# Experts of a mixture layer as twenty jobs of equal shape, with rows scattered to their tokens

## Chip, cores and metric

The kernel runs on one core of one Trainium2 chip. The metric is the time of one execution in microseconds of the device. Below, TensorE is PE in the profile (PEld its weight loads), VectorE is DVE, ScalarE is ACT, GpSimd is POOL and SyncE, which only issues transfers, is SP.

## What is computed

Two images of 256 channels and 32x32 pixels go through a deformable attention block with an MLP, then a linear attention over 2048 tokens of 256 elements, then a mixture of 16 experts with a fixed capacity. The change touches the last of these alone. The reference for it:

```python
logits = xf @ switch_w.T + switch_b              # 2048 tokens, 16 experts
probs = softmax(logits)
route_probs, routes = max(probs), argmax(probs)
pos = cumsum(one_hot(routes))[token, route] - 1  # place in the expert's queue
capacity = int(1.2 * N / E)                      # 153
keep = pos < capacity
buf = zeros((E, capacity, D)).at[routes, pos].set(xf)
y = einsum('ecd,efd->ecf', buf, expert_w) + expert_b[:, None, :]
gathered = y[routes, minimum(pos, capacity - 1)]
out = where(keep, gathered, xf) * route_probs
t = t + out                                      # xf is the layer norm of t
```

A token beyond its expert's capacity passes as its own normalised row. All of it is in float32.

## The kernel before

The program is a row of stages, each a block of five instruction streams (one per engine) with a barrier between blocks. The order in each stream is written out by hand, and semaphores order the streams among each other. The names of the code are used below.

**The stages ahead.** A first block makes the queries, keys and the table for the bias network. A second, long one (to about 870 us) runs the bias network for 16 image-head pairs; near its end SP fills the DRAM tensor `expert_in` with zeros from the tile `zeros`, five transfers at L776, and waits for them (L777) before the block ends. The third block holds the MLP and, behind it, the linear attention in `LA_STEPS` steps with the routing. There ScalarE writes the normalised tokens `xf` (L1535), VectorE works out for each token its expert, its place and the row of `expert_in` (`idx_u[:, 0]`, L1714), and POOL scatters `xf` to these rows, sixteen indirect transfers of 128 tokens (L1311), four at a time. A token over capacity gets a row number beyond the tensor, so that its write is left out.

**The expert block (L1772 to L1909).** `expert_in` has 16 x 153 rows of 256 elements. SP waits until all scatters have landed and loads expert e in two parts, 128 rows and 25 rows (`PARTS`), into a ring of four (`e_in`, L1799). TensorE turns it (`turn`, L1846): four transposes against the identity, two channel tiles times two parts. ScalarE copies the result to `e_cm` (L1827). TensorE multiplies (`expert`, L1857): for each part two accumulating matmuls of 256 columns, with the expert's weights moving; an f32 matmul is two records in the profile. VectorE adds the expert's bias out of PSUM (L1902), one instruction for each part, into `e_out`, and SP stores both parts to `expert_out` (L1811), a tensor of the same shape as `expert_in`. TensorE's program turns expert e ahead of multiplying expert e-1.

VectorE starts the block with the row numbers for the way back (`idx_u[:, 1]`, L1883), the route probabilities, and sixteen products that add the dropped tokens' part to the residual `t_tm` (L1893).

**The way back.** When all expert rows are stored, POOL gathers them in token order from `expert_out`, sixteen indirect transfers (L1791). VectorE multiplies each tile by `keep_c` and adds `t_tm` (L1908), TensorE transposes it (L1875), ScalarE copies four tiles at once (L1834), and SP stores 512 KB to `out` (L1816), four times.

Of the kernel before, what the change touches and what calls it, by code (L numbers as in the profile page):

```python
# [24 lines left out]
F32 = mybir.dt.float32  # L25
# [7 lines left out]
P = 128  # L33
# [17 lines left out]
SLOTS = E * CAP  # L51
ZERO_ROWS = 4
assert SLOTS % ZERO_ROWS == 0
ZERO_DMAS = -(-SLOTS // (ZERO_ROWS * P))
# [35 lines left out]
def build(nc, a, out):  # L90
    buf_dram = nc.dram_tensor("expert_in", (SLOTS, C), F32, kind="Internal").ap()
    y_dram = nc.dram_tensor("expert_out", (SLOTS, C), F32, kind="Internal").ap()
# [4 lines left out]
    with ExitStack() as ctx:  # L97
# [95 lines left out]
        zero_ready, zero_filled = sem("zero_ready"), sem("zero_filled")  # L193
# [442 lines left out]
        zeros = lay(ZERO_ROWS * C)  # L636
# [81 lines left out]
        with ExitStack() as mid:  # L718
# [38 lines left out]
            def _(sp):  # L757
# [14 lines left out]
                sp.wait_ge(zero_ready, 1)  # L772
                zr = zeros.rearrange("p (r c) -> p r c", c=C)
                for r in range(0, SLOTS, ZERO_ROWS * P):
                    n = min(ZERO_ROWS * P, SLOTS - r) // ZERO_ROWS
                    sp.dma_start(buf_dram[r:r + ZERO_ROWS * n].rearrange("(p r) c -> p r c", r=ZERO_ROWS),  # L776
                                 zr[0:n]).then_inc(zero_filled, 16)  # L777
# [3 lines left out]
            def _(pool):  # L781
# [6 lines left out]
                nc.gpsimd.memset(zeros, 0.0).then_inc(zero_ready, 1)  # L788
# [414 lines left out]
        eb = al(E, C)  # L1203
        qk_cm = lay(2, 4, P)
        cx_sb = lay(2, CT, P)
        xf_at = lay.at
        xf = lay(NT, C)
# [10 lines left out]
        lg_t = xl(P)  # L1218
        assert RG * DH == P
# [46 lines left out]
        def _(sp):  # L1266
# [5 lines left out]
                         ).then_inc(eb_in, 16)  # L1272

        @block.gpsimd
        def _(pool):

            for n in range(NBK):
# [6 lines left out]
                           allow_small_or_imprecise_dtypes=True).then_inc(iota_ready, 1)  # L1284
            pool.wait_ge(zero_filled, 16 * ZERO_DMAS)
# [224 lines left out]
        def _(act):  # L1510
# [17 lines left out]
            for step in range(LA_STEPS):  # L1528
# [3 lines left out]
                if group is not None:  # L1532
                    act.wait_ge(rs_ready, group + 1)
                    for i in range(group * RG, (group + 1) * RG):
                        ins = nc.scalar.activation(xf[:, i], t_tm[:, i], ACT.Identity, scale=rstd[:, i:i + 1],  # L1535
# [229 lines left out]
        E_RING, CM_RING = 4, 3  # L1765
        e_in = lay(E_RING, 2, C)
        e_cm = lay(CM_RING, CT, CAP)
        e_out = lay(E_RING, 2, C)
        yg = lay(NT, C)
        o_cm = lay(CT, 2, IB)  # L1770
        PARTS = [(0, P), (P, CAP - P)]
        with ExitStack() as moe:  # L1772
            def esem(name):
                return moe.enter_context(nc.semaphore(name))

            dve_e, e_turned, e_kept, y_done, y_kept, f_ready, f_turned, f_kept = (
                esem(n) for n in "dve_e e_turned e_kept y_done y_kept f_ready f_turned f_kept".split())
            stored = [esem(f"stored{i}") for i in range(2)]
            e_loaded = [esem(f"e_loaded{i}") for i in range(E_RING)]
            y_out = [esem(f"y_out{i}") for i in range(E_RING)]  # L1780
            gathered = [esem(f"gathered{n}") for n in range(NBK)]
            block = moe.enter_context(nc.Block())

            @block.gpsimd
            def _(pool):

                pool.wait_ge(idx_ready, NT // RG + 1)
                for i in range(E_RING):
                    pool.wait_ge(y_out[i], 32 * (E // E_RING))
                for t in range(NT):  # L1790
                    nc.gpsimd.indirect_dma_start(  # L1791
                        yg[:, t], None, y_dram, IndirectOffsetOnAxis(ap=idx_u[:, 1, t:t + 1], axis=0),
                        bounds_check=SLOTS - 1, oob_is_err=False).then_inc(gathered[t // TB], 16)

            @block.sync
            def _(sp):
                def load(e):
                    for i, (r, n) in enumerate(PARTS):
                        sp.dma_start(e_in[0:n, e % E_RING, i], buf_dram[e * CAP + r:e * CAP + r + n]  # L1799
                                     ).then_inc(e_loaded[e % E_RING], 16)  # L1800

                sp.wait_ge(scattered, 16 * NT)
                for e in range(E_RING):
                    load(e)
                for e in range(E):
                    if e + E_RING < E:
                        sp.wait_ge(e_turned, e + 1)
                        load(e + E_RING)
                    sp.wait_ge(y_kept, e + 1)
                    for i, (r, n) in enumerate(PARTS):  # L1810
                        sp.dma_start(y_dram[e * CAP + r:e * CAP + r + n], e_out[0:n, e % E_RING, i]  # L1811
                                     ).then_inc(y_out[e % E_RING], 16)
# [9 lines left out]
            def _(act):  # L1822
                for e in range(E):
                    act.wait_ge(e_turned, e + 1)
                    if e >= CM_RING:
                        act.wait_ge(y_done, e - CM_RING + 1)
                    nc.scalar.activation(e_cm[:, e % CM_RING],  # L1827
                                         ps[:, e % CM_RING, 0:CT * CAP].rearrange("p (c n) -> p c n", c=CT),
# [9 lines left out]
            def _(pe):  # L1838

                def turn(e):  # L1840
                    pe.wait_ge(e_loaded[e % E_RING], 32 * (e // E_RING + 1))
                    if e >= CM_RING:
                        pe.wait_ge(e_kept, e - CM_RING + 1)
                    for ct in range(CT):
                        for i, (r, n) in enumerate(PARTS):
                            last = pe.transpose(ps[:, e % CM_RING, ct * CAP + r:ct * CAP + r + n],  # L1846
                                                e_in[0:n, e % E_RING, i, ct * P:(ct + 1) * P], ident[0:n, 0:n])
                    last.then_inc(e_turned, 1)

                def expert(e):  # L1850
# [142 lines left out]
```

## Time and profile before

| | us |
|---|---|
| median of 3 runs (lowest, highest) | 1256.66 (1255.86, 1261.09) |
| the profiled execution | 1258.84 |
| its span, first to last instruction | 1256.9 |
| busy: PE / DVE / ACT / POOL | 1130.3 / 1030.4 / 932.7 / 129.0 |
| expert block to the last product, from the first load | 1168.1 to 1222.4 |
| way back, to the end of the span | 1222.4 to 1256.9 |

The shares of busy time over the whole span (PE 90%, DVE 82%) come from the long middle stage and say nothing about the end. There the page's strip of 40 slices shows PE at 7 to 9 tenths, then at 2, and POOL, which is nearly idle elsewhere, at 5 tenths in the last slice. The span is from the first to the last instruction; the time of an execution is some 2 us more.

### The profile page before, as it was taken

The numbers are of one execution on the slowest core, as the hardware profiler recorded it, in microseconds if no ns is written. First come the engines' busy times: TensorE is split into PE (matmuls) and PEld (weight loads), VectorE is DVE, ScalarE is ACT, GpSimd is POOL, SyncE is SP. The second block draws the span as 40 slices with busy tenths as digits, with TensorE's granted clock in tenths as the row PEclk, the third lists the DMA queues.
The fourth block names the chain that finished last, engine by engine and source line by source line (L and its number), as shares of the span: only waits on it lengthen the run. The fifth ranks groups of instructions, "written<-read, shape, count | busy, mean of one in ns | idle before, by whom it ended". The sixth has DMA issues, their size and how long they took to land. (4 is left out here: it accounts for less than half of the span.)

```text
span 1256.9 us, 23602 instructions
## 1 busy us (share of the span) xinstructions
PE 1130.3 (90%) x9576; PEld 495.5 (39%) x9576; DVE 1030.4 (82%) x1353; ACT 932.7 (74%) x1100; POOL 129.0 (10%) x93
## 2 busy tenths in 40 slices
PE   5359999999999999999999999998999799885792
PEld 2212223232332332332323323323888677763341
DVE  6779999999999999999999999995555589984322
ACT  3659999999999999999999999997555435442011
POOL 0010110110110101101101101000000110212005
PEclk9579999999999999999999999999999999996695
DMA  2161010110110110101101103000000100020224
GB/s 108 44 224 34 1 35 7 29 35 1 35 35 1 35 34 2 35 11 25 35 2 35 35 2 114 2 1 1 1 1 1 67 1 2 18 83 14 77 90 134
DMA packets 23307, 45.51 MB, mean 36 GB/s; under 512 B 5032, under 2 KB 10748, under 8 KB 22303
## 3 DMA queue, kind: packets, MB, share of 16 engines
q1 hardware_dynamic: 21664, 40.27, 10.6%
q0 software_dynamic: 1536, 3.72, 0.9%
q8 instruction: 78, 1.28, 0.4%
q14 instruction: 29, 0.24, 0.1%
HBM read 34.58 MB, written 9.87 MB: 35 GB/s over the span
## 5 line engine op out<-in xcount | busy, mean ns | idle before, releaser
L870 DVE SCALAR_TENSOR_TENSOR front_arena<-t_tm,cols_sb 128x1024 f32<-128x1024 f32 x512 | 640.9, 1297 | 9.4 <-PEq L798 8.9
L816 PE MATMUL ps<-front_arena,pbw_sb 64*64 64x512 f32 x4096 | 483.4, 601 | 14.6 <-DVE front_arena L879 10.8
L912 ACT ACTIVATE front_arena<-ps,cols_sb 128x1024 f32<-128x1024 f32 x384 | 421.2, 1121 | 39.7 <-PE ps L816 39.7
L816 PEld LDWEIGHTS ps<-front_arena,pbw_sb 64*64 64x64 f32 x4096 | 135.9, 132 | 355.7 <-ACT front_arena L912 222.3
L836 PE MATMUL ps<-front_arena,pbw_sb 128*32 128x512 f32 x2048 | 246.1, 598 | 0.0
L900 ACT ACTIVATE front_arena<-front_arena 128x1024 f32<-128x1024 f32 x224 | 237.8, 1062 | 7.9 <-DVE front_arena L870 7.9
L912 ACT ACTIVATE front_arena<-ps,pb_merged 128x1024 f32<-128x1024 f32 x128 | 145.0, 1133 | 0.0
L785 POOL TENSOR_SCALAR t_tm<-t_tm,negs 128x1024 f32<-128x1024 f32 x15 | 70.2, 4677 | 628.8 <-DMA t_tm<-log_offsets 628.7
L879 DVE TENSOR_SCALAR front_arena<-front_arena 128x1024 f32<-128x1024 f32 x160 | 110.2, 689 | 0.0
L836 PEld LDWEIGHTS ps<-front_arena,pbw_sb 128*32 128x32 f32 x2048 | 53.4, 109 | 128.6 <-issue 78.6
L823 PE MATMUL ps<-yp,alpha 64*64 64x512 bf16 x512 | 50.7, 376 | 0.0
L1827 ACT ACTIVATE tail_arena<-ps 128x306 f32<-128x306 f32 x16 | 6.8, 427 | 55.8 <-PE ps L1846 55.8
L1139 DVE TENSOR_TENSOR hid_lo<-mlp_arena,hid_hi 128x512 fp32r<-128x512 f32 x32 | 22.2, 693 | 25.1 <-ACT hid_hi L1083 25.1
L1902 DVE TENSOR_TENSOR tail_arena<-ps,attn_tm 128x256 f32<-128x256 f32 (+1 forms) x32 | 11.9, 414 | 35.6 <-PE ps L1857 35.6
L1030 PE MATMUL ps<-mlp_lo,hid_hi 128*128 128x256 f32 x128 | 37.5, 293 | 0.0
L1545 ACT ACTIVATE tail_arena<-ps 128x256 f32<-128x256 f32 x16 | 6.1, 381 | 40.9 <-PE ps L1358 40.9
L1032 PE MATMUL ps<-mlp_hi,hid_lo 128*128 128x256 f32 x128 | 36.2, 283 | 0.0
L1031 PE MATMUL ps<-mlp_hi,hid_hi 128*128 128x256 f32 x128 | 36.2, 283 | 0.0
L1280 POOL TENSOR_TENSOR t_tm<-t_tm,rows_sb 128x1024 f32<-128x1024 f32 x4 | 9.6, 2394 | 220.6 <-DVE attn_tm L185 220.6
L1078 ACT ACTIVATE mlp_arena<-ps,cols_sb 128x512 f32<-128x512 f32 x32 | 22.0, 688 | 12.3 <-PE ps L1007 12.1
L823 PEld LDWEIGHTS ps<-yp,alpha 64*64 64x64 bf16 x512 | 16.2, 107 | 35.3 <-issue 35.3
L1002 PE MATMUL ps<-xn_hi,z_lo 128*128 128x512 f32 x64 | 26.5, 414 | 3.1 <-ACT xn_hi L1070 2.8
(247 smaller groups left out, 1273.1 us busy)
## 6 DMA issues: line engine op xcount, KB each, us to landing
t_tm<-log_offsets SPq DMA_DIRECT2D x64, 256.0 KB, 4.5
x_cm<-in_x_cm SPq DMA_DIRECT2D x2, 1024.0 KB, 7.4
mlp_w_sb<-in_mlp_t SPq DMA_DIRECT2D x2, 1024.0 KB, 7.4
ew_a_sb<-in_ew_t SPq DMA_DIRECT2D x1, 2048.0 KB, 13.0
expert_in<-front_arena SPq DMA_DIRECT2D x4, 512.0 KB
mlp_w_sb<-in_ew_t SPq DMA_DIRECT2D x1, 2048.0 KB, 7.1
attn_tm<-in_expert_b SPq DMA_DIRECT2D x1, 2048.0 KB, 7.1
tail_arena<-expert_in SPq DMA_DIRECT2D x16, 128.0 KB
```

Source lines behind the costliest of these rows:

```text
L785: nc.gpsimd.tensor_scalar(t, t, negs[:, 0:1], negs[:, 1:2], ALU.mult, ALU.add).then_inc(tab_ready, 1)
L816: last = pe.matmul(ps[i * HID:(i + 1) * HID, bank(s) + j, :], w2[r], h1[r, i * IB:(i + 1) * IB], start=True, stop=not merged(s))
L823: last = pe.matmul(ps[i * HID:(i + 1) * HID, bank(s) + j, :], alpha[r], y.unsqueeze(2).to_broadcast([HID, W // NI, W]), start=False, stop= ...
L836: last = pe.matmul(ps[n * DH:(n + 1) * DH, SIM, :], strip[:, JU - 1 - u:JU - 1 - u + DH], h2[:, s % H2_RING, j], start=False, stop=t >= JF ...
L870: nc.vector.scalar_tensor_tensor(z1[:, s % Z_RING], tab[b][0][:, f, :].unsqueeze(1).to_broadcast([P, W, W]), cols[:, C_W1:C_W1 + 1], tab[b ...
L879: nc.vector.tensor_scalar(z, z, 0.0, None, ALU.max).then_inc(h1_ready_v, 1)
L900: nc.scalar.activation(z, z, ACT.Relu).then_inc(h1_ready_a, 1)
L912: nc.scalar.activation(h2[:, s % H2_RING].rearrange("p j n -> p (j n)"), ps[:, bank(s):bank(s) + 2, :].rearrange("p a n -> p (a n)"), ACT. ...
L1002: pe.matmul(ps[:, 4 + i % 2, :], mlp1_lo[:, ct, cols_m], xn2_hi[:, ct], start=ct == 0, stop=False)
L1030: pe.matmul(y, hid_hi[:, m, tok], mlp2_lo[:, m], start=False, stop=False, skip_group_check=True)
L1031: pe.matmul(y, hid_hi[:, m, tok], mlp2_hi[:, m], start=False, stop=False, skip_group_check=True)
L1032: last = pe.matmul(y, hid_lo[:, m, tok], mlp2_hi[:, m], start=False, stop=m == MT - 1, skip_group_check=True)
```

## The change

The experts' 153 rows are cut into jobs of 128 rows. Sixteen jobs are an expert's first 128 rows. Each of the four others takes the 25 further rows of four experts, at partitions 0, 32, 64 and 96 of one tile (`rest_in`), with each expert's products on 32 columns of TensorE's array. The list `JOBS` puts a rest job behind the seventh, tenth, thirteenth and sixteenth full one.

Rows travel with their token's number. `expert_in` gets 257 columns: the last holds the token as an unsigned integer, written ahead by POOL into `xf[:, :, C]` and carried by the same scatter. Rows that no token fills hold `FAR`, a number past the end. As soon as VectorE has added a job's bias, POOL scatters its 128 rows straight to the token's row of the new tensor `token_out`, and `expert_out` with its stores and gathers is gone. At the end SP loads `token_out` in order, four plain transfers of 512 KB.

With it come: zero fills of `token_out` (four transfers more at L776's place), four loads that lay out the biases for rest jobs (`rest_eb`, in the space of `qkv_t`), a ring of eight for loads, half of the dropped tokens' products moved in between the sums of jobs 4 to 11, and no second row number. A slot of `e_in` may only be loaded anew when its scatter has landed, since the scatter reads its indices there.

```diff
-ZERO_DMAS = -(-SLOTS // (ZERO_ROWS * P))
+ZERO_DMAS = -(-SLOTS // (ZERO_ROWS * P)) + TOK // (ZERO_ROWS * P)
...
+                for r in range(0, TOK, ZERO_ROWS * P):
+                    sp.dma_start(z_dram[r:r + ZERO_ROWS * P].rearrange("(p r) c -> p r c", r=ZERO_ROWS),
+                                 zeros[:, :, 0:C]).then_inc(zero_filled, 16)
...
+            nc.gpsimd.iota(token_f, [[P, NT]], base=0, channel_multiplier=1,
+                           allow_small_or_imprecise_dtypes=True).then_inc(iota_ready, 1)
+            pool.wait_ge(iota_ready, 2)
+            nc.gpsimd.tensor_scalar(xf[:, :, C].bitcast(U32), token_f, 0.0, None, ALU.add).then_inc(iota_ready, 1)
...
+        IN_RING, CM_RING, Y_RING, OUT_RING, RESTS = 8, 3, 4, 4, E // GL
...
+        JOBS = [("full", e) for e in range(E)]
+        for g in range(RESTS):
+            JOBS.insert(4 * g + 7, ("rest", g))
...
             def _(pool):
-                pool.wait_ge(idx_ready, NT // RG + 1)
-                for i in range(E_RING):
-                    pool.wait_ge(y_out[i], 32 * (E // E_RING))
-                for t in range(NT):
+                nc.gpsimd.memset(rest_in, 0.0).then_inc(cleared, 1)
...
+                for j in range(NJ):
+                    pool.wait_ge(y_kept, j + 1)
                     nc.gpsimd.indirect_dma_start(
-                        yg[:, t], None, y_dram, IndirectOffsetOnAxis(ap=idx_u[:, 1, t:t + 1], axis=0),
-                        bounds_check=SLOTS - 1, oob_is_err=False).then_inc(gathered[t // TB], 16)
+                        z_dram, IndirectOffsetOnAxis(ap=job_in(j)[:, C:C + 1].bitcast(U32), axis=0),
+                        e_out[:, j % OUT_RING], None,
+                        bounds_check=TOK - 1, oob_is_err=False).then_inc(sent[j % OUT_RING], 16)
...
+                for e in range(IN_RING):
+                    load(e)
+                sp.wait_ge(cleared, 4)
+                for g in range(RESTS):
+                    load_rest(g)
+                for e in range(IN_RING, E):
+                    j = job_of(e - IN_RING)
+                    sp.wait_ge(sent[j % OUT_RING], 16 * (j // OUT_RING + 1))
+                    load(e)
+                for i in range(OUT_RING):
+                    sp.wait_ge(sent[i], 16 * ((NJ - 1 - i) // OUT_RING + 1))
+                for n in range(NBK):
+                    sp.dma_start(yg[:, n * TB:(n + 1) * TB],
+                                 z_dram[n * IB:(n + 1) * IB].rearrange("(t p) c -> p t c", p=P)).then_inc(loaded[n], 16)
...
+                def products(j):
+                    kind, i = JOBS[j]
+                    pe.wait_ge(e_kept, j + 1)
+                    if j >= Y_RING:
+                        pe.wait_ge(y_kept, j - Y_RING + 1)
+                    y = ps[:, CM_RING + j % Y_RING, 0:C]
+                    for ct in range(CT):
+                        if kind == "full":
+                            last = pe.matmul(y, e_cm[:, j % CM_RING, ct], weights(i)[:, ct],
                                              start=ct == 0, stop=ct == CT - 1)
+                        else:
+                            for q in range(GL):
+                                r = slice(q * DH, (q + 1) * DH)
+                                last = pe.matmul(y[r], e_cm[:, j % CM_RING, ct, r], weights(i * GL + q)[:, ct],
+                                                 start=ct == 0, stop=ct == CT - 1)
...
+                for j, (kind, i) in enumerate(JOBS):
+                    dve.wait_ge(y_done, j + 1)
+                    if j >= OUT_RING:
+                        dve.wait_ge(sent[j % OUT_RING], 16 * (j // OUT_RING))
+                    nc.vector.tensor_tensor(e_out[:, j % OUT_RING], ps[:, CM_RING + j % Y_RING, 0:C],
+                                            eb[:, i] if kind == "full" else rest_eb[:, i], ALU.add).then_inc(y_kept, 1)
+                    if 4 <= j < 4 + NT // 2:
+                        t = NT // 2 + j - 4
+                        ins = nc.vector.scalar_tensor_tensor(t_tm[:, t], xf[:, t, 0:C], drop_c[:, t:t + 1], t_tm[:, t],
+                                                             ALU.mult, ALU.add)
```

TensorE's order in the middle of the expert block, before: an expert's four transposes out of `tail_arena` (L1846), then the products of the expert ahead of it (L1857), with the weights out of `ew_a_sb`.

```order
L1846 MATMUL ps<-consts_sb,tail_arena 128x128 [waits e_kept,e_loaded3]
L1846 MATMUL ps<-consts_sb,tail_arena 128x25
L1846 MATMUL ps<-consts_sb,tail_arena 128x128
L1846 MATMUL ps<-consts_sb,tail_arena 128x25
L1857 MATMUL ps<-ew_a_sb,tail_arena 128x256 [waits y_kept,e_kept]
L1857 MATMUL ps<-ew_a_sb,tail_arena 128x256
L1857 MATMUL ps<-ew_a_sb,tail_arena 25x256 x2
```

The same place with the change: the turn of a job (L1890), the products of a full job (L1905) and of the first rest job (L1910).

```order
L1890 MATMUL ps<-consts_sb,tail_arena 128x128 [waits e_kept,rest_loaded]
L1890 MATMUL ps<-consts_sb,tail_arena 128x128
L1905 MATMUL ps<-ew_a_sb,tail_arena 128x256 [waits y_kept,e_kept]
L1905 MATMUL ps<-ew_a_sb,tail_arena 128x256
L1890 MATMUL ps<-consts_sb,tail_arena 128x128 [waits e_kept,loaded3]
L1890 MATMUL ps<-consts_sb,tail_arena 128x128
L1910 MATMUL ps<-ew_a_sb,tail_arena 32x256 [waits y_kept,e_kept]
L1910 MATMUL ps<-ew_a_sb,tail_arena 32x256 x7
```

The 25-row transposes and products are gone from between the 128-row ones; eight products of 32 rows stand together, once for four experts.

SP's queue in the expert block, before, is a load and a store of two parts in turn; with the change the loads of further rows (L1836) stand ahead of the reloads (L1831), which wait for scatters, and the loads in token order (L1852) end it.

```order
L1831 DMA tail_arena<-expert_in 128x257 [waits scattered]
L1831 DMA tail_arena<-expert_in 128x257 x7
L1836 DMA tail_arena<-expert_in 25x257 [waits cleared]
L1836 DMA tail_arena<-expert_in 25x257 x15
L1831 DMA tail_arena<-expert_in 128x257 [waits sent0]
L1831 DMA tail_arena<-expert_in 128x257 [waits sent1]
...
L1852 DMA tail_arena<-token_out 128x4x256 [waits sent2,sent3,sent1,sent0]
L1852 DMA tail_arena<-token_out 128x4x256 x3
```

The stores of `expert_out` have left SP; POOL's queue in this block is a memset, one instruction on four columns and twenty indirect transfers, each behind a wait for `y_kept`.

## Rows read from the trace of the kernel before

**Rows 1.** The chain that ended last: start us, us, engine, tile, line.
```profile
1168.05 0.33 SPq L1799
...
1168.43 2.44 DMA tail_arena<-expert_in
...
1222.42 0.76 DVE tail_arena L1902 x2
...
1245.70 2.77 DMA tail_arena<-expert_out,idx_u
```
**Rows 2.** Two stretches: busy us by engine, then PE clock, DMA share, GB/s.
```profile
1171.00:1183.00 12.00, 11.99 (x30) 5.79 (x30) 5.82 (x16) 1.28 (x3) 0.00 (x0) 0.50 0.20 65
1183.00:1222.40 39.40, 39.39 (x163) 21.02 (x163) 9.98 (x27) 5.55 (x13) 0.00 (x0) 1.00 0.30 95
```
**Rows 3.** Timeline, weight loads of products: start us, us, engine, line [idle before].
```profile
1173.51 1.35 PEld L1857 LDWEIGHTS ps<-ew_a_sb,tail_arena 128*128 128x128 f32 x4
...
1175.52 0.16 PEld L1857 LDWEIGHTS ps<-ew_a_sb,tail_arena 128*25 128x25 f32 x2 [0.65 <-issue]
...
1186.41 0.73 PEld L1857 LDWEIGHTS ps<-ew_a_sb,tail_arena 128*128 128x128 f32 x4
...
1187.48 0.56 PEld L1857 LDWEIGHTS ps<-ew_a_sb,tail_arena 128*25 128x25 f32 x4 [0.33 <-issue]
...
1189.31 0.73 PEld L1857 LDWEIGHTS ps<-ew_a_sb,tail_arena 128*128 128x128 f32 x4
```
**Rows 4.** Timeline, bias network's third layer and four transposes of `xf`.
```profile
767.80 1.92 PE L836 MATMUL ps<-front_arena,pbw_sb 128*32 128x512 f32 x16
...
1126.70 0.47 PEld L1445 LDWEIGHTS ps<-consts_sb,tail_arena 128*128 128x128 f32 x4
```
**Rows 5.** Timeline, scatters of `xf` and VectorE beside them.
```profile
1125.73 0.97 POOL L1311 DMA_INDIRECT expert_in<-tail_arena,idx_u  x1 [0.30 <-issue]
1125.83 0.43 DVE L1647 TENSOR_TENSOR tail_arena<-tail_arena 128x256 f32<-128x256 f32 x1
...
1159.98 0.16 DVE L1714 TENSOR_TENSOR idx_u<-x_cm 128x4 uint32<-128x4 f32 x1
1160.98 0.99 POOL L1311 DMA_INDIRECT expert_in<-tail_arena,idx_u  x1 [3.06 <-DVE idx_u L1714]
...
1164.83 0.97 POOL L1311 DMA_INDIRECT expert_in<-tail_arena,idx_u  x1 [0.30 <-issue]
```
**Rows 6.** The gathers' line (count, ns, first and last start), then timeline of the last tiles.
```profile
L1791 POOL DMA_INDIRECT tail_arena<-expert_out,idx_u x16: 994/998/1088, 1226.0 to 1245.7; - x16
...
1248.49 1.67 DVE L1908 SCALAR_TENSOR_TENSOR tail_arena<-tail_arena,x_cm,t_tm 128x256 f32<-128x256 f32 x4 [3.57 <-DMA tail_arena<-expert_out,idx_u]
...
1250.31 1.94 PE L1875 MATMUL ps<-consts_sb,tail_arena 128*128 128x128 f32 x8 [3.30 <-DVE tail_arena L1908]
1252.29 1.02 ACT L1834 ACTIVATE tail_arena<-ps 128x1024 f32<-128x1024 f32 x1 [4.22 <-PE ps L1875]
```
**Rows 7.** Transfers: issues, KB, us to landing; then landing of line L1311's scatters.
```profile
mlp_w_sb<-in_ew_t SPq DMA_DIRECT2D x1, 2048.0 KB, 7.1
...
out_wt_sb<-in_out_wt SPq DMA_DIRECT2D x1, 256.0 KB, 2.9
...
DMA to landing us min/median/max: 2.2/2.4/3.1
```
**Rows 8.** A stretch after the zero fill; timeline where bias network ends and the tail starts.
```profile
780.00:782.00 2.00, 2.00 (x17) 0.42 (x16) 2.00 (x4) 2.00 (x3) 0.00 (x0) 1.00 0.00 0
...
866.43 3.71 PE L836 MATMUL ps<-front_arena,pbw_sb 128*32 128x512 f32 x32
...
1005.84 0.73 POOL L1297 TENSOR_TENSOR tail_arena<-tail_arena 128x256 f32<-128x256 f32 x1 [2.93 <-DVE tail_arena L1662]
```
**Rows 9.** Two stretches where the linear attention starts, columns as in rows 2.
```profile
1005.60:1009.00 3.40, 3.32 (x10) 2.89 (x11) 0.50 (x2) 0.40 (x2) 0.73 (x1) 0.50 0.00 0
1009.00:1012.00 3.00, 2.85 (x17) 2.31 (x16) 2.38 (x6) 1.61 (x5) 0.28 (x1) 1.00 0.00 0
```

More of the change, by code:

```diff
@@ L1218, in build @@
         lg_t = xl(P)
+        token_f = xl(NT)
         assert RG * DH == P
@@ L1272, in _ @@
                          ).then_inc(eb_in, 16)
+            sp.wait_ge(qkv_low, 1)
+            for i in range(GL):
+                src = a["expert_b"].rearrange("a (g i c) -> a i g c", g=E // GL, i=GL)[:, i]
+                sp.dma_start(rest_eb[i * DH:(i + 1) * DH], src.to_broadcast([DH, E // GL, C])
+                             ).then_inc(eb_in, 16)
         @block.gpsimd
@@ L1822, in _ @@
             def _(act):
[L1823 to L1828, printed above, removed]
+                for j in range(NJ):
+                    act.wait_ge(e_turned, j + 1)
+                    if j >= CM_RING:
+                        act.wait_ge(y_done, j - CM_RING + 1)
+                    nc.scalar.activation(e_cm[:, j % CM_RING],
+                                         ps[:, j % CM_RING, 0:C].rearrange("p (c n) -> p c n", c=CT),
                                          ACT.Copy).then_inc(e_kept, 1)
@@ L1838, in _, with turn @@
             def _(pe):
[L1840 to L1843, printed above, removed]
+                def turn(j):
+                    kind, i = JOBS[j]
+                    if kind == "full":
+                        pe.wait_ge(loaded[i % IN_RING // 2], 32 * (i // IN_RING + 1))
+                    else:
+                        pe.wait_ge(rest_loaded, 16 * E)
+                    if j >= CM_RING:
+                        pe.wait_ge(e_kept, j - CM_RING + 1)
@@ L1844, in turn, with weights @@
                     for ct in range(CT):
-                        for i, (r, n) in enumerate(PARTS):
-                            last = pe.transpose(ps[:, e % CM_RING, ct * CAP + r:ct * CAP + r + n],
-                                                e_in[0:n, e % E_RING, i, ct * P:(ct + 1) * P], ident[0:n, 0:n])
+                        last = pe.transpose(ps[:, j % CM_RING, ct * P:(ct + 1) * P],
+                                            job_in(j)[:, ct * P:(ct + 1) * P], ident)
                     last.then_inc(e_turned, 1)
-                def expert(e):
-                    w = ew_a[:, e] if e < E // 2 else ew_b[:, e - E // 2]
-                    pe.wait_ge(e_kept, e + 1)
-                    if e >= E_RING:
-                        pe.wait_ge(y_kept, e - E_RING + 1)
-                    for i, (r, n) in enumerate(PARTS):
-                        for ct in range(CT):
-                            last = pe.matmul(ps[0:n, CM_RING + e % E_RING, i * C:(i + 1) * C],
-                                             e_cm[:, e % CM_RING, ct, r:r + n], w[:, ct],
-                                             start=ct == 0, stop=ct == CT - 1)
+                def weights(e):
+                    return ew_a[:, e] if e < E // 2 else ew_b[:, e - E // 2]
@@ L1860, in expert @@
                     last.then_inc(y_done, 1)
                 pe.wait_ge(w_e, 32)
-                for e in range(E + 1):
-                    if e < E:
-                        turn(e)
-                    if e >= 1:
-                        expert(e - 1)
-                pe.wait_ge(y_kept, E)
+                for j in range(NJ + 1):
+                    if j < NJ:
+                        turn(j)
+                    if j >= 1:
+                        products(j - 1)
+                pe.wait_ge(y_kept, NJ)
```

98 lines of the change are left out of this document (49 added, 49 removed).

## The prediction

> **What bounds the kernel now.** I read the chain of waits first, from its end backwards. In its last 90 us it is one long string [rows 1]: the first expert block lands at 1170.87 us, TensorE's products end at 1222.4 where VectorE takes the last two, and the last of sixteen gathers lands at 1248.5; the span ends at 1256.9. So the tail is three stretches in a row, each of which waits for the one before: 51.4 us of TensorE from 1171.0, 26.1 us from the last product to the last gathered row, and 8.4 us from there to the end. The stages ahead of 1168 us are touched only at their edges.
>
> The table of stretches tells how fast TensorE ran [rows 2]: from 1171 to 1183 us at a granted clock of 0.50 (1.2 GHz), then at 1.00 (2.4 GHz), busy all the time at both. The timeline of weight loads gives the price of the pieces [rows 3]. An f32 matmul is two records. The four records of an expert's 128 rows take 2.01 us at the lower level (1173.51 to 1175.52) and 1.06 at the upper (1186.41 to 1187.48). From one expert's products to the next's it is 2.90 us when warm (1186.41 to 1189.31), so little more than a third is the 128-row products. The rest goes to the transposes and to 25-row pieces that cost nearly as much as whole ones.
>
> **The change, part by part.**
>
> *TensorE.* Per expert it drops two transposes of 25 rows and two matmuls (four records) of 25 rows. It adds four jobs in which the 25 rows of four experts stand together: two transposes and eight matmuls of 32 columns. A full job is two 128x128 transposes and four records. Four 128x128 transposes with no 25-row ones between them are 0.47 us at the upper level [rows 4], so 0.24 for two: 0.24 + 1.06 = 1.30 us, and twice 0.24 + 2.01 = 2.49 at the lower. A rest job has 16 records on four column tiles. Nearest is the third layer of the bias network, which does just that with 512 columns: 16 records in 1.92 us [rows 4], 0.12 each. At 256 columns half of it is 0.96 us if the tiles overlap as there, and 1.92 if the row's time doesn't depend on the columns; I take 1.06, as for a full job, near the lower end, since the tile form is the same and the columns are halved; the upper end would add 0.9 to each of four jobs.
>
> *POOL.* Sixteen gathers at the end become twenty scatters inside the stage. The nearest row is the scatter of normalised tokens [rows 5]: issues start 1.28 us apart (1160.98 to 1164.83 for three steps), 0.97 of it busy, and the first starts 0.84 us after the indices were ready. Each scatter now waits for its own sum; behind it on POOL stand only later scatters. At the upper clock TensorE (1.30) and POOL (1.28 here, 1.31 for the gathers [rows 6]) are level; I take 1.30 per job.
>
> *The ring.* VectorE's sum of job j waits until scatter j-4 has landed; the round is 0.4 for the sum (0.76 for two [rows 1]), 0.84, 0.97 and 2.25 to land (from 1165.80, the end of the last scatter's issue [rows 5], to SP's first load at 1168.05 [rows 1]), 4.5 us for four jobs, 1.12 each, below 1.30. Behind that wait on VectorE stand the next sums, and eight dropped-token terms of 0.42 us (same form as the four products of 1.67 [rows 6]) that moved into jobs 4 to 11: 0.8 of 1.30. TensorE waits for VectorE four products later. It holds.
>
> *SP.* Eight loads of 128 rows, then sixteen of 25 rows, then eight reloads. At 0.33 us an issue [rows 1] the sixteenth small one leaves 8 us after 1168 and, with the first load's 2.44, lands near 1179; the first rest job is the eighth and is due after 1185. The first turn now waits for two loads of 128 rows in place of 128 and 25, one issue later: 0.33 us. A reload waits for the scatter of the job that used its slot, since that row holds the indices; it has eight jobs of time for some 7 us. Stores of sums, 32 issues, go.
>
> *The final stretch.* In place of sixteen gathers, four plain loads of 512 KB. 256 KB landed in 2.9 us, 2048 KB in 7.1 [rows 7], so 2.3 us for each further MB: 3.5 for the first chunk, the others 1.2 apart. Then VectorE's four products per chunk (1.67), eight transposes (1.94), a copy of 1.02 [rows 6], and 3.6 for the store (from 1253.3, where the last copy ends, to 1256.9). VectorE ends chunk n at 5.2 + 1.67n, but TensorE at the lower clock needs 1.94 each and ends at 7.1, 9.1, 11.0 and 13.0; plus 1.0 and 3.6 makes 17.6 us. It was 30.9 from the first gather at 1226.0.
>
> *Edges.* Four more zero fills (2 MB) follow five; those were over at 780 us, and that stage's products run to 870 [rows 8], so the fill is hidden with over 70 us of room. An index column is written on POOL at the start of the tail, where POOL sits idle for 2.9 us before the key sums [rows 8]; two instructions on 16 columns fit. The four extra loads of biases go right behind that of all biases, in the stage before. Rows of 257 elements in the scatters ahead of 1168 us: only the last one's landing counts, some tenths either way.
>
> *The sum.* First turn at 1171.3. I let the clock rise at 1183 as before, the row nearest to this. Of 11.7 us at the lower level 0.6 goes to the first copy (an estimate: one four times as wide is 1.02 [rows 6]); 11.1 / 2.49 = 4.5 jobs. The other 15.5 at 1.30 are 20.2 us: last product at 1203.2, 19.2 us earlier than now. Sum, wait, issue and landing (0.4 + 0.84 + 0.97 + 2.25): 1207.7. Final stretch 17.6: the span ends at **1225.3**, 31.6 us less than 1256.9. The profiled execution took 1258.84 and comes to 1227.2; it stands 2.2 over the median 1256.66 of the runs, so **1225 us** for the median.
>
> **A rule that speaks against it.** A scatter issue at 1125.73 us ran 0.97 us while VectorE added two SBUF tiles at 1125.83 [rows 5]; the scatters without such a neighbour took 0.97 to 0.99. The Trainium skill (SBUF — State Buffer, "Who interferes with whom") holds that VectorE, when both its inputs are in SBUF, shares a port with GpSimd's reads, and whoever is second blocks. The eight dropped-token terms are of this kind and now lie between scatters; by that rule each could hold a scatter for 0.4 us, 3.4 us in all, and the sum would be 1228. By the row it is nothing, and I take nothing.
>
> **The rivals.**
>
> *POOL hides no latency.* If the 0.84 us between a ready sum and the issue recurs for each scatter, since each waits for its own semaphore and not for one that covers four, a job costs 0.84 + 0.97 = 1.81 us; twenty are 36.2 against 31.9, and the first product's 2.4 stands ahead: +6.7, **1232 us**. Against it: the gap of 0.3 between issues shows that the queue prepares the next while one runs. Column tiles that run one by one (16 x 0.265 = 4.2 us, +2.9 for each of four) give 1237; the bias network's row speaks against that. Together 0.15.
>
> *The clock.* It was granted 0.50 from 1005.6 to 1009 and 1.00 right after, 3.4 us past an idle stretch [rows 9]. A rise so early would put 8.3 us of slow work (3.3 jobs) at 1.30, 4.0 us less: 1221, and 1218 with a warm TensorE in the final stretch. On the other side TensorE now has pauses behind POOL; at 0.50 throughout, twenty jobs are 49.8 us against 31.3, +18.5: **1243**. Busy without pause as long as it is slow (2.49 over 1.30), it should rise: 0.08.
>
> *Slower: scatters that land late.* Scatters of 1 KB rows into DRAM ran beside no loads so far; they landed 2.2 to 3.1 us after issue [rows 7]. Now eight reloads run beside them. The ring's pace is (2.2 + landing) / 4, so from 3.0 us on it sets the pace, and past about 9 us the kernel is no faster (19 steps and one landing eat the 31.6 us): at 11.5 a step takes 3.4 us, 19 of them 65, and the time is **1271 us**. The transfers are 128 KB each and the DMA share was 0.30 while the stage loaded and stored as much [rows 2], so 0.03; a landing in between, or two of the above at once, ends within half a per cent of now: 0.04.
>
> *The change is not what it says:* that the jobs are not equal. If the rest jobs waited for their sixteen loads, TensorE would show a pause before the first of them; at most 2 us, within the range.
>
> **How the numbers follow.** Forecast with the early clock, 1218 to 1230: 0.65. POOL or column tiles, 1230 to 1238: 0.15. Clock low throughout, 1243: 0.08. No change: 0.04. Slower: 0.03. Under 1218: 0.05, if loads and a warm TensorE give more than the rows. The range 1218 to 1238 holds the first two, 0.80. Half a per cent, about 6.3 us, is what a measurement of this kernel can tell from no change; all cases but two are faster by more: 0.93, 0.04, 0.03.
>
> **What would show it.** TensorE's stage from first transpose to last product near 32 us, not 51; its clock at 1.00 after some 12 us or less; scatters to the token rows 1.3 us apart in the later half, each landing within 3 us; 1.06 us for a rest job's matmuls; 17 to 18 us from the last landing to the end, and the stages ahead of 1168 us unmoved. Wrong would be: scatters 1.8 apart, VectorE waiting long for a landing, a clock of 0.50 past 1190, or a start of the stage after 1169.

## The result

The changed kernel's median is 1227.54 us (1224.35 to 1229.10, four runs) beside 1258.88 for the kernel before on the same chip: 31.3 us less, and a ratio of 0.9742, 95% interval 0.9711 to 0.9774, so 2.6% faster. A second measurement on another chip gave 1225.07 against 1259.99, ratio 0.9716 (0.9696 to 0.9737). The forecast was 1225, range 1218 to 1238. The profiled execution took 1224.35 us with a span of 1222.6, against 1258.84 and 1256.9: 34.3 us less. It stands 3.2 under its own median, as that of the kernel before stood 2.2 over the median first shown.

The chain that ended last, in the changed kernel (start us, us, what); it answers to [rows 1]:

```profile
1168.78 0.34 SPq L1831
...
1169.17 2.70 DMA tail_arena<-expert_in
...
1172.00 0.67 PE ps L1890 x2
...
1173.14 2.07 PE ps L1905 x4
1175.21 0.43 PE ps L1890 x2
...
1179.23 0.22 PE ps L1890 x2
1179.45 0.86 PE ps L1905 x4
1180.32 0.22 PE ps L1890 x2
...
1182.17 3.23 DMA token_out<-tail_arena
...
1186.11 4.90 DMA token_out<-tail_arena
...
1192.33 0.84 POOL token_out L1823
...
1202.58 2.13 DMA token_out<-tail_arena
...
1204.79 4.12 DMA tail_arena<-token_out
...
1218.32 1.02 ACT tail_arena L1875
```

Read it from the end: the last copy, the first load of the token rows, the landing of the last scatter, then POOL back to 1192, ahead of it two scatters that landed late (3.2 and 4.9 us after their issue began), and only before those TensorE. The engine that ends the stage is no longer TensorE. Four stretches, columns as in [rows 2]:

```profile
1172.00:1176.60 4.60, 4.55 (x13) 3.51 (x14) 1.55 (x4) 1.15 (x3) 0.07 (x1) 0.50 0.64 174
1176.60:1199.40 22.80, 21.04 (x156) 15.25 (x155) 10.75 (x26) 6.51 (x17) 16.50 (x17) 1.00 0.41 122
1199.40:1204.70 5.30, 0.00 (x0) 0.00 (x0) 0.42 (x1) 0.00 (x0) 3.24 (x4) 0.93 0.11 35
1204.70:1222.60 17.90, 5.51 (x32) 5.09 (x32) 6.43 (x16) 4.10 (x4) 0.00 (x0) 0.69 0.68 234
```

TensorE ends at 1199.35 (a rest job begun at 1198.28 lasts 1.07), 27.35 us after its first turn in place of 51.4, but POOL issues scatters for over three microseconds more. Its timeline says why (start us, us, idle time before):

```profile
1176.53 1.05 POOL L1823 DMA_INDIRECT token_out<-tail_arena  x1 [6.46 <-DVE tail_arena L1949]
1178.32 0.98 POOL L1823 DMA_INDIRECT token_out<-tail_arena  x1 [0.74 <-DVE tail_arena L1949]
...
1190.04 0.98 POOL L1823 DMA_INDIRECT token_out<-tail_arena  x1 [0.30 <-issue]
1192.31 0.98 POOL L1823 DMA_INDIRECT token_out<-tail_arena  x1 [1.29 <-DVE tail_arena L1949]
1193.59 0.98 POOL L1823 DMA_INDIRECT token_out<-tail_arena  x1 [0.30 <-issue]
...
1202.58 0.98 POOL L1823 DMA_INDIRECT token_out<-tail_arena  x1 [0.30 <-issue]
```

From 1192.31 to 1202.58 are eight steps of 1.28 us, each 0.98 of issue and 0.30 between. From the first scatter (1176.53) to the last are 26.05 us; nineteen steps of 1.28 would be 24.3. Most of the rest is two longer gaps: 0.74 us ahead of the second scatter, whose job TensorE still began at the lower clock, and 1.29 at 1192.31, behind the late landing. But for these, POOL's twenty scatters are the stage from the first one on.

Where the 34.3 us went: the first load is issued 0.7 later (1168.78 against 1168.05) and the first turn follows 0.3 later still; from first turn to last product 24.05 less; from there to the last landing 5.4 in place of 26.1, 20.7 less; the final stretch 17.9 in place of 8.4, 9.5 more.

### The profile page after: what moved, and what is told of

The parts are those of the page before. It is cut to its first block and busy times, and to the rows that moved or that the text cites. A ratio compares the mean times of both kernels' runs of the same rounds, so it can differ in the third digit from the quotient of the medians.

```text
span 1222.6 us, 23556 instructions
## 1 busy us (share of the span) xinstructions
PE 1104.0 (90%) x9552; PEld 488.6 (40%) x9552; DVE 1026.4 (84%) x1340; ACT 933.2 (76%) x1104; POOL 132.1 (11%) x102
## 5 line engine op out<-in xcount | busy, mean ns | idle before, releaser
L790 POOL TENSOR_SCALAR t_tm<-t_tm,negs 128x1024 f32<-128x1024 f32 x15 | 67.5, 4502 | 630.7 <-DMA t_tm<-log_offsets 630.6
L844 PEld LDWEIGHTS ps<-front_arena,pbw_sb 128*32 128x32 f32 x2048 | 53.5, 109 | 128.6 <-issue 78.6
L1565 ACT ACTIVATE tail_arena<-ps 128x256 f32<-128x256 f32 x16 | 6.1, 381 | 40.9 <-PE ps L1378 40.9
L1868 ACT ACTIVATE tail_arena<-ps 128x256 f32<-128x256 f32 x20 | 7.7, 383 | 33.5 <-PE ps L1890 33.4
L1666 DVE RECIPROCAL tail_arena<-tail_arena 128x256 f32<-128x256 f32 x16 | 27.9, 1744 | 0.0
```

Source lines behind the costliest of these rows:

```text
L790: nc.gpsimd.tensor_scalar(t, t, negs[:, 0:1], negs[:, 1:2], ALU.mult, ALU.add).then_inc(tab_ready, 1)
L844: last = pe.matmul(ps[n * DH:(n + 1) * DH, SIM, :], strip[:, JU - 1 - u:JU - 1 - u + DH], h2[:, s % H2_RING, j], start=False, stop=t >= JF ...
L1666: link(nc.vector.reciprocal(rk[:, t % 2], rk[:, t % 2]))
```

## The experiments

Whole runs of one kernel spread over some 4 to 9 us. The profiles show where part of that lies: the first load of the expert stage is issued anywhere from 1166.9 to 1173.6 us. So beside the ratios I use the time from that issue to the end of the span, **the tail**: 88.9 us before, 53.8 after.

**Either half alone.** The first takes the scatters out again and keeps the equal jobs:

```diff
-                for j in range(NJ):
-                    pool.wait_ge(y_kept, j + 1)
-                    nc.gpsimd.indirect_dma_start(z_dram, ...
+                for t in range(NT):
+                    nc.gpsimd.indirect_dma_start(yg[:, t], None, z_dram, ...
@@ sync: each sum to its rows by slot, 1 store of a full job, 4 of a rest job
```

> The twenty equal jobs alone: sums are stored by SP to rows by slot, and the sixteen final gathers of the kernel before are back; no scatter. Theory (both parts of the change pay, and POOL's scatters set the pace of the stage): the stage ends 1 to 4 us earlier than in the changed kernel, as no scatter paces it, and the way back costs 29 to 30 us from the last store as before in place of 20, so 1231 to 1238 us, ratio to the kernel before 0.980 to 0.985. Rival (the equal jobs bring nothing, and all of the gain is the way back): 1250 to 1259 us.

Measured: 1234.72, ratio 0.9802 (0.9780 to 0.9824), tail 63.7. The last two pieces of its chain that matter:

```profile
1196.34 1.05 PE ps L1918 x16
...
1221.54 2.81 DMA tail_arena<-token_out,idx_u
```

Its last product ends at 1197.4, 25.6 us after the first turn at 1171.81: with no scatter to pace it the stage is TensorE's, 1.7 us shorter than in the changed kernel. The way back then costs the 27 us to the last gather. The theory's number; the rival is out.

The second keeps the two parts of an expert and scatters both:

```diff
-        JOBS = [("full", e) for e in range(E)]
+        PARTS = [(0, P), (P, REST)]
+        NJ = E
@@ gpsimd
+                    for i, (r, n) in enumerate(PARTS):
+                        nc.gpsimd.indirect_dma_start(z_dram, ... e_out[0:n, e % OUT_RING, i], ...
```

> The scatter alone: each expert stays in two parts of 128 and 25 rows, both parts are scattered (32 scatters), and the end is the changed kernel's. Theory: TensorE sets the stage as before, so the last product stays near 1222 us and the final stretch saves 9 to 12 us: 1246 to 1250 us, ratio 0.990 to 0.993. Rival (the stage was never set by the two parts of an expert; the scatters of POOL set it, 32 at 1.28 us or 41 us): last product near 1213 us and 1237 to 1240 us. Third question: after how long does the granted clock rise with the old mix of jobs: near 12 us as before, or near 5 us as with the equal jobs.

Measured: 1249.28, ratio 0.9911 (0.9895 to 0.9928), tail 78.0. VectorE's longest wait by name, then two scatters of one expert:

```profile
DVE tail_arena L1921 <- PE ps L1880: 34.8, 16, 6.3
```
```profile
1185.70 0.99 POOL L1810 DMA_INDIRECT token_out<-tail_arena  x1 [0.66 <-issue]
1186.99 0.93 POOL L1810 DMA_INDIRECT token_out<-tail_arena  x1 [0.31 <-issue]
```

The last product ends at 1220.9, the theory's 1222: an expert takes the 2.90 us of [rows 3], and the two scatters (2.5) fit into it. So 10.9 us of the tail is the way back alone, 25.2 the equal jobs alone, and 36.1 is their sum; together they gave 35.1 here and 36.2 in the second profile of the changed kernel (tail 52.7). The parts add up. To the third question the answer is 7 us: the clock rose near 1178.9, 7.2 us after the first turn at 1171.6, neither of the two.

So neither half is free of the clock. With the two parts scattered, the stage from first turn to last product is 2.1 us shorter than before (49.3 against 51.4) though its jobs are the same; with the equal jobs alone the clock rose 5.0 us after the first turn, 7 us sooner than before. For these an estimate: at 5.1 us an expert at the lower level (1173.5 to 1178.6 in the kernel before) and 2.90 at the upper, 7 us sooner is 1.4 experts and some 3 us of the 25.2.

**What sets the pace of the stage.** Three edits price POOL and TensorE apart. Every scatter twice:

```diff
+                    for dst in (z_dram, twin_dram):
-                        nc.gpsimd.indirect_dma_start(z_dram, ...
+                        nc.gpsimd.indirect_dma_start(dst, ...
```

> The changed kernel with each sum scattered a second time, to a tensor that nobody reads: POOL's price per job doubled, TensorE's untouched. Theory (POOL's pace of 1.28 us a job sets the stage): 20 x 1.28 = 25.6 us longer, 1250 to 1254 us. Rival 1 (TensorE or the ring sets it, POOL only keeps up): 40 scatters need 51 us in all cases, so the rival differs in the landings: the ring's round grows over 5.2 us and more than 26 us are added. Rival 2 (the issue of a second scatter overlaps the first): under 15 us longer.

Measured: 1248.22, ratio 0.9893 (0.9876 to 0.9909), tail 77.6, 23.8 us over the changed kernel's.

```profile
1226.47 0.98 POOL L1825 DMA_INDIRECT token_out<-tail_arena  x1 [0.30 <-issue]
1227.76 0.98 POOL L1825 DMA_INDIRECT token_twin<-tail_arena  x1 [0.30 <-issue]
1229.04 0.98 POOL L1825 DMA_INDIRECT token_out<-tail_arena  x1 [0.30 <-issue]
```

From the first scatter (1180.08) to the last (1230.32) are 50.2 us, 39 steps of 1.29; in the changed kernel 26.05. These 24.2 us more are the theory's 25.6 less what the gaps of 1.29 and 0.74 held beyond 0.30, which a fuller queue hides. Neither rival's figure came (over 26, under 15). Whole runs, 19 to 22 us longer by the ratios, came out 2 us under the range I gave.

Every product twice, and every turn twice:

```diff
-                    for ct in range(CT):
+                    for ct in [*range(CT), *range(CT)]:
                         if kind == "full":
                             last = pe.matmul(...
```
```diff
-                    for ct in range(CT):
+                    for ct in [*range(CT), *range(CT)]:
                         last = pe.transpose(ps[:, j % CM_RING, ct * P:(ct + 1) * P],
```

> The changed kernel with every product done twice (the second pass starts its sum anew): TensorE's price per job 1.08 + 0.87 = 1.95 us at the upper clock, POOL's 1.28 untouched. Theory (POOL sets the pace and TensorE has 0.2 us per job to spare): 0.67 us per job over some 18 jobs, and the low clock's first jobs dearer: 11 to 14 us longer. Rival 1 (TensorE sets the pace in the changed kernel): 20 x 0.87 = 17.4 us and more. Rival 2 (the ring and its landings set it): under 5 us longer.

> The changed kernel with every tile turned twice: 0.22 us more per job on TensorE, so 1.30 us, the job price of the prediction, beside POOL's 1.28. Theory (POOL sets the pace): 0 to 1.2 us longer, of which 0.4 to 0.7 us is the first turn at the low clock. Rival (TensorE sets it): 20 x 0.22 = 4.4 us longer.

Measured: products 1238.94, ratio 0.9823 (0.9790 to 0.9856), tail 67.1; turns 1227.28, ratio 0.9734 (0.9700 to 0.9768), tail 56.1. POOL's timeline, first of the one, then of the other:

```profile
1187.52 0.98 POOL L1823 DMA_INDIRECT token_out<-tail_arena  x1 [0.97 <-DVE tail_arena L1949]
1189.47 0.98 POOL L1823 DMA_INDIRECT token_out<-tail_arena  x1 [0.97 <-DVE tail_arena L1949]
```
```profile
1182.71 0.98 POOL L1823 DMA_INDIRECT token_out<-tail_arena  x1 [0.32 <-issue]
1184.01 0.98 POOL L1823 DMA_INDIRECT token_out<-tail_arena  x1 [0.33 <-issue]
```

With the products doubled, POOL waits 0.97 us for each sum and the step is 1.95, TensorE's price; the tail is 13 to 14 us longer and whole runs, by the ratios, 10 to 13, the theory's 11 to 14 or just under. With the turns doubled the step is 1.30: 0.22 us more on TensorE cost 0.02 a full job, and some 0.3 at each of three rest jobs (two steps of 1.42 to 1.47). By whole runs that kernel can't be told from the changed one; its tail is 2.3 to 3.4 us longer, more than I gave, and 2.0 of it is in the last copies, which wait 3.8 us for stores against 1.8. So on a full job TensorE has 0.2 us to spare and not more.

**Loads beside scatters.** A ring of sixteen tiles, every load ahead:

```diff
-        IN_RING, CM_RING, Y_RING, OUT_RING, RESTS = 8, 3, 4, 4, E // GL
+        IN_RING, CM_RING, Y_RING, OUT_RING, RESTS = 16, 3, 4, 4, E // GL
@@ sync: after load_rest
+                for e in range(E // 2, E):
+                    load(e)
```

> The changed kernel with a ring of sixteen expert tiles, so that every load is issued ahead and none beside the scatters. Theory (loads that refill the ring make scatters land late, 3.2 to 4.9 us against 2.1 to 2.5, and starve TensorE once): no landing over 2.6 us, no wait of TensorE for a load after the first, the one gap of 1.29 us between scatters gone; 1.0 to 1.3 us faster than the changed kernel, ratio 0.973. Rival (the late landings are POOL's queue itself): the landings stay and the time is unchanged, or is up to 1 us longer as the first tile lands among more loads.

Measured: 1225.18, ratio 0.9725 (0.9704 to 0.9745), tail 53.5. The edit also had four tiles to a semaphore, not two, so the first turn waited for four and came 4.4 us after the first issue in place of 3.2. First to last scatter is 24.8 us in place of 26.05, so the gap did go, and the late first turn took it back; but in the second profile of the changed kernel, with its ring of eight, it is 24.9. The landings did not behave as the theory had it:

```profile
DMA to landing us min/median/max: 2.1/2.4/4.0
```

The second profile of the changed kernel shows 2.1/2.4/3.7 and no gap over 0.6 us, the first 2.1/3.1/4.0. How late scatters land varies from execution to execution, and the reloads aren't shown to be the reason.

**What is left to gain.** Unread products while TensorE waits for the first tiles; then these with sixteen tiles, eight output tiles and four result tiles; then the same with three unread products in the stage in place of six:

```diff
+            for _ in range(12):
+                pe.matmul(ps[:, WO_BANK, 0:C], ident, consts[:, 0:C], start=True, stop=True)
@@ at the stage's start, ahead of the first turn
+                for _ in range(6):
+                    pe.matmul(ps[:, 7, 0:C], ident, consts[:, 0:C], start=True, stop=True)
```

> The changed kernel unchanged, as the reference of its companions on the same chip: ratio near 0.974. Its profile tells whether the clock rises again some 5 us after the first turn and whether the landings of 3 to 5 us and the one gap of 1.3 us between scatters come back (theory: they are the kernel's own) or not (rival: that one run's).

> The changed kernel, with 18 products of 256 columns that nobody reads while TensorE waits for the first tiles (12 after its last product of the stage ahead, 6 right before the first turn). Theory (the upper clock is granted after a stretch of work, and the stage then begins at it): first turn at the upper clock, first sum and with it the first of the 20 scatters 1.3 to 1.6 us earlier, and since POOL sets the pace from there, the end too: 1.2 to 1.6 us faster than the changed kernel. Rival (the clock does not rise by then, or the ring or the reloads take the time back): within 0.5 us of it.

> All four remedies together: the products that nobody reads, all sixteen loads ahead (the first pairs by themselves, so that the first turn waits for two tiles), eight output tiles in place of four (no sum waits for a landing), four tiles for the results (no copy waits for a store). Theory (each is its own term): 1.4 for the clock, 1.0 for the gap, 0.6 for the store, so 2.5 to 3.5 us faster than the changed kernel, ratio to the kernel before 0.971 to 0.972, and 20 scatters 1.28 us apart without a gap, as only POOL is left to set the pace. Rival (the first loads now land among more loads): 1 us of it is lost to a later first turn.

> The four remedies together, with 3 products that nobody reads in place of 6 right before the first turn: those six ended 0.7 us after the first tiles could have been turned. Theory: first scatter 6.7 to 7.0 us after the first load of the stage is issued (7.5 with six, 7.8 and 8.0 in the changed kernel), and from there 20 scatters in 24.4 to 24.7 us and the final stretch as before: stage and end together 50.5 to 51.0 us against 53.8 and 52.7 in the changed kernel. By the time of whole runs 1.5 to 3 us, which the spread of what comes ahead of the stage may hide. Rival (the clock falls again ahead of the first turn): as with six.

Measured: the changed kernel 0.9716 (0.9696 to 0.9737), with unread products 0.9717 (0.9698 to 0.9736), all together 0.9719 (0.9698 to 0.9741), the shorter form 0.9708 (0.9679 to 0.9737). None can be told from the changed kernel. Tails: 52.7, 52.3, 51.4, 51.8, in the direction of the theories but short of their size. With six products ahead of it the clock rose 0.8 us after the first turn, and the first scatter began 3.6 us after that turn in place of 4.5; but the six ran past the landing of the first tiles, so the first turn itself came 4.0 us after the first issue in place of 3.2 to 3.4. The shorter form, in four stretches:

```profile
1164.40:1168.00 3.60, 3.60 (x11) 2.88 (x11) 0.84 (x5) 0.00 (x0) 1.16 (x2) 0.50 0.00 0
1168.50:1174.50 6.00, 3.98 (x19) 3.22 (x18) 0.74 (x3) 0.00 (x0) 3.09 (x4) 1.00 0.09 31
1175.00:1181.50 6.50, 5.15 (x16) 3.68 (x15) 3.41 (x9) 1.15 (x3) 0.30 (x1) 0.50 0.60 178
1182.00:1190.00 8.00, 8.00 (x57) 6.33 (x56) 4.65 (x12) 2.68 (x7) 5.49 (x7) 1.00 0.74 229
```

The clock did go up on unread work and fell again before the first turn at 1176.64, so the rival named for it holds. The third stretch is the stage's first 5 us at the lower level, as without the remedy.

The eight output tiles answer another question. With them no sum waits for a landing, and in the profile with six products the twenty scatters take 24.7 us from first to last, within 0.3 of the 24.9 of the changed kernel's second profile with four tiles. One landing there took 5.6 us and held nothing up. So the ring of four costs next to nothing in the second profile; in the first a late landing does.

**The clock once more.** The kernel before, unchanged:

> The kernel before, unchanged, looked at a second time. Question: is the 11.7 us after which its clock rose in the expert stage the kernel's own (then it comes back within 1 us) or is the instant of the rise not fixed by the kernel (then it lies elsewhere, anywhere from 3 to 12 us, as in the other profiles).

Measured: 1257.86; first turn at 1169.80, and

```profile
1169.80:1181.50 11.70, 11.70 (x29) 5.64 (x29) 5.55 (x15) 1.28 (x3) 0.00 (x0) 0.50 0.21 68
1182.00:1190.00 8.00, 8.00 (x34) 4.27 (x34) 1.59 (x5) 1.28 (x3) 0.00 (x0) 1.00 0.32 99
```

So in both its profiles it takes some 12 us. With equal jobs it was 3.7 to 5.2 us in the eight profiles with at most three unread products ahead of them, and 7 with the two parts scattered. What sets the instant stays open.

## Why the prediction held, and which of its terms were off

*What bounds, and how much the parts bring.* Right: three stretches in a row, and the two halves of the change add up (25.2 and 10.9), each with its share of an earlier clock. The forecast of the span was 1225.3, 2.7 over the profiled one: the first turn came 0.7 later, the stage was 3.7 shorter and the final stretch 0.3 longer.

*A full job, 1.30 us.* Mis-sized. It is 1.08: 0.22 for the turn and 0.86 for the four products, as the chain shows. The 1.06 of [rows 3] ran to the start of the 25-row pieces and held a pause of 0.33 us, which the row at 1187.48 shows, where the shape changes. That 1.30 served in the sum all the same is luck as far as TensorE goes: POOL's 1.28 stood beside it. At the lower level 2.07 + 0.43 = 2.50, forecast 2.49.

*A rest job, 1.06.* Right: the matmuls take 1.07; the weight loads pause 0.17 us ahead of them and 0.4 to 0.5 behind. With its turn a rest job takes 1.31 (1187.02 to 1188.33, from turn to turn), so here TensorE has nothing to spare. Column tiles overlap at 256 columns too. The price of the rival that runs them one by one was short by the turn: 4.2 less 1.06 is 3.2 more a job, not 2.9, which makes 1238 of its 1237.

```profile
1182.63 0.59 PEld L1910 LDWEIGHTS ps<-ew_a_sb,tail_arena 128*32 128x32 f32 x16 [0.17 <-issue]
1182.63 1.07 PE L1910 MATMUL ps<-ew_a_sb,tail_arena 128*32 128x256 f32 x16
...
1187.45 0.48 DVE L1953 SCALAR_TENSOR_TENSOR t_tm<-tail_arena,x_cm,t_tm 128x256 f32<-128x256 f32 x1
1187.47 0.98 POOL L1823 DMA_INDIRECT token_out<-tail_arena  x1 [0.30 <-issue]
...
1191.11 0.42 DVE L1949 TENSOR_TENSOR tail_arena<-ps,qkv_t_sb 128x256 f32<-128x256 f32 x1 [1.90 <-DMA token_out<-tail_arena]
...
1191.34 0.44 PE L1890 MATMUL ps<-consts_sb,tail_arena 128*128 128x128 f32 x2 [1.70 <-DMA tail_arena<-expert_in]
```

*POOL's pace.* Right in size (1.28), and of more weight than I gave it. I wrote that TensorE at 1.30 and POOL were level; in sixteen of twenty jobs TensorE is 0.2 us faster, so once the clock is up POOL alone sets the stage. The rival of 0.84 us at every scatter is out: 0.30.

*The clock.* Mis-sized: it rose at 1176.6, 4.6 us after the first turn and not 11.7. The early-clock rival priced 8.3 us less at the lower level at 4 us; by the same arithmetic 7.1 us less are 2.9 jobs at 1.30 in place of 2.49, an estimate of 3.4. As long as the clock is low, TensorE's 2.50 a job lies well over POOL's 1.28 and an earlier rise shortens the stage: the second scatter came 1.79 behind the first, the third 1.28 behind the second. From first turn to last landing the stage took 32.7 against 36.4, so 3.7 less, about that price.

The last product came 4.5 us sooner after the first turn than forecast (27.35 against 31.9); the way from there to the last landing, where POOL catches up, took 5.4 in place of 4.5. Two terms of that way were off and offset each other in part: the last scatter waited 2.5 us behind earlier ones (VectorE had its sum ready at 1200.12) where the forecast has 0.84, and it landed 2.13 us after its issue began, where the forecast has 0.97 for the issue and then 2.25. No run changes the clock and nothing else, so how much of the 3.7 is the clock's isn't shown.

*The ring and late landings.* "It holds" was right in effect, but the sign "each landing within 3 us" failed: the median was 3.1 in the first profile, the longest 4.0. VectorE waited eight times for a landing, 6.8 us in all, mostly while POOL was busy anyway. One wait did cost: the sum at 1191.11 (above) with TensorE idle for a reload beside it, and from it POOL's gap of 1.29, 1.0 more than the usual 0.30. That reload, for which the forecast saw time enough, came 1.7 us late. The second profile hasn't that gap.

*The final stretch, 17.6.* Measured 17.9, near by luck, as its errors offset. The first chunk took 4.12, not 3.5; after that VectorE is the pace of the first two copies, 1.64 apart, and the stores that of the last two. TensorE, at the upper level from about 1214, is not.

```profile
1209.00 6.43 DVE L1958 SCALAR_TENSOR_TENSOR tail_arena<-tail_arena,x_cm,t_tm 128x256 f32<-128x256 f32 x16 [8.88 <-DMA tail_arena<-token_out]
...
1210.82 4.45 PE L1927 MATMUL ps<-consts_sb,tail_arena 128*128 128x128 f32 x24 [11.47 <-DVE tail_arena L1958]
...
1215.58 1.06 PE L1927 MATMUL ps<-consts_sb,tail_arena 128*128 128x128 f32 x8 [0.31 <-ACT tail_arena L1875]
1216.67 1.02 ACT L1875 ACTIVATE tail_arena<-ps 128x1024 f32<-128x1024 f32 x1 [1.22 <-PE ps L1927]
1218.32 1.02 ACT L1875 ACTIVATE tail_arena<-ps 128x1024 f32<-128x1024 f32 x1 [0.62 <-DMA out<-tail_arena]
```

The stores of that stretch, then their time from issue to landing:

```profile
1213.84 5.90 SPq L1857 DMA_DIRECT2D out<-tail_arena  x4
DMA to landing us min/median/max: 2.7/2.7/2.8
```

Two waits I had not named: two tiles take turns, so the third copy waits for the first store and the last for the second. The view puts the third copy's 1.22 us down to TensorE, whose 24 matmuls for the first three chunks were over at 1215.3; but the first store, issued at 1213.84, landed near 1216.6, just before that copy's start, and three other profiles put the same 1.2 us down to the store. With four tiles (all remedies together, six products) the four copies take 5.4 us from the first start to the last end, here 6.55.

*The rule that speaks against it.* In the row of the prediction POOL was first and VectorE second. Here a dropped-token term of 0.48 us started 0.02 before a scatter (rows at 1187.45 and 1187.47 above), and the scatter took 0.98; the other scatters took 0.98 to 1.07. The Trainium skill (SBUF — State Buffer, "Who interferes with whom") says that a VectorE instruction with two SBUF inputs contends with a GpSimd instruction that reads SBUF; the prediction's alternative carried this over to the issue of a scatter, 0.4 us for each term. This trace doesn't bear that out, and taking nothing was right, where the alternative had 3.4 us.

*Stages ahead "unmoved".* Nearly: the stage began 0.7 us later. As a sign, "a start of the stage after 1169" told nothing: in the second profile it began at 1170.89. In 990 to 1003 us the granted clock differs between the kernel before (its second profile) and the changed one, in this order:

```profile
990.00:1003.00 13.00, 8.54 (x65) 7.80 (x64) 5.82 (x18) 1.99 (x5) 2.74 (x3) 1.00 0.43 163
```
```profile
990.00:1003.00 13.00, 9.50 (x60) 9.04 (x59) 4.82 (x16) 0.86 (x3) 2.60 (x4) 0.76 0.41 158
```

The stage around it takes about 1.5 us longer (two of POOL's starts, 984.90 and 1000.16 before, are 983.53 and 1000.30 with the change); that the clock is the cause isn't shown. The clock there was below 1.00 in all ten profiles with equal jobs and at 1.00 in the three with two parts, though the code there is the same in all but the edges; why stays open.

## What to carry to other kernels

A duration read up to the next record holds the pause before it: when a change takes away the shapes that alternate, price the piece by the engine's own time and not by the distance to the next. When two engines come out level in a forecast, the sum hides which of them sets the pace, and a small change on the other brings next to nothing (here 0.22 us more a job on TensorE cost 0.02); doubling each engine's work in turn tells which it is. Work that can't start before everything is done (here gathers behind the last store) can be worth moving into a stage even at its full price per instruction. Under the stage's own step (two scatters, 2.5, beside 2.90 for an expert) it cost the stage nothing; a little above it (1.28 beside 1.08) the stage grew by 1.7 us, and the tail still fell by 9.9 (63.7 to 53.8).

## What the hardware showed beyond that

A scatter of 25 rows occupies POOL nearly as long as one of 128: 0.93 against 0.99 us. The Trainium skill (DMA: Bandwidth & Descriptors, "SWDGE vs HWDGE vs iDMA") describes software on GpSimd that computes one descriptor pair for each DMA operation. No row here shows the descriptors; in these rows the price goes by the instruction and hardly by its rows, so fewer and fuller scatters are what helps.

The upper clock level is easily lost: in the shorter form above TensorE paused from 1171.7 to 1173.7, worked again, and was back at 0.50 by 1175.
